# Halving y once in the token stage, with a DMA transpose on the way out and a transposing load on the way into the experts

**Profiler page.** How to read it: one execution, slowest core, us unless ns; L and a number is a source line. 1 busy time by engine, 2 the same in 40 slices (tenths; PEclk the granted TensorE clock), 3 DMA queues, 4 the chain that set the end, 5 groups by cost and what they waited for, 6 DMA issues and landing times.

```text
span 489.2 us, 10704 instructions
## 1 busy us (share of the span) xinstructions
PE 391.3 (80%) x2531; PEld 271.8 (56%) x2532; DVE 277.9 (57%) x899; ACT 235.7 (48%) x490; POOL 168.3 (34%) x170
## 2 busy tenths in 40 slices
PE   5053799999999406298887999999999999999932
PEld 3032588777887202165554666666666666666522
DVE  1377678888885685467876444444544454443420
ACT  2120576776665526367675434444444444344420
POOL 2032438777765511134462221222122212212211
PEclk9657799999999756779999999999999999999986
DMA  8826367767765149933453665565566556557571
GB/s 244 249 73 225 86 212 262 262 232 235 249 233 173 43 109 318 367 68 61 91 86 70 108 110 99 88 118 105 87 103 112 101 88 113 107 89 100 105 78 13
DMA packets 91132, 69.35 MB, mean 142 GB/s; under 512 B 70683, under 2 KB 85932, under 8 KB 90616
## 3 DMA queue, kind: packets, MB, share of 16 engines
q1 hardware_dynamic: 82498, 55.35, 43.3%
q0 software_dynamic: 8032, 13.15, 14.2%
q10 hardware_dynamic: 576, 0.53, 0.4%
HBM read 42.24 MB, written 12.36 MB: 112 GB/s over the span
## 4 chain that ended last, share of the span: by engine, by line
PE 52%; DMA 12%; issue 11%; POOL 10%; DVE 7%; SPq 4%; ACT 2%; POOLq 0%; DVEq 0%; ACTq 0%
PE bank L1275 15%; PE bank L1276 15%; PE bank L1277 15%; DMA w_all<-in_x 6%; POOL routed_rows L533 4%; DMA both<-routed_rows 3%; DMA both<-both 2%; PE bank L1199 2%; POOL both L492 2%; PE bank L1284 2%; DVE both L1067 1%; POOL r_y L497 1%; POOL q_ L497 1%; DVE w_all L994 1%; POOL pw_idx L489 1%
## 5 line engine op out<-in xcount | busy, mean ns | idle before, releaser
L1275 PE MATMUL bank<-w_all,both 128*128 x576 | 175.7, 311 | 19.6 <-issue 13.2
L1276 PE MATMUL bank<-w_all,both 128*128 x576 | 177.2, 311 | 0.0
L1277 PE MATMUL bank<-w_all,both 128*128 x576 | 175.2, 310 | 0.0
L554 POOL DMA_INDIRECT out_rows<-both,tok x36 | 57.0, 1583 | 189.7 <-DVE both L1083 178.1
L1275 PEld LDWEIGHTS bank<-w_all,both 128*128 128x128 f16 x576 | 57.1, 99 | 51.6 <-issue 27.8
L696 ACT CAST both<-both 128x512 f16<-128x512 f32 x72 | 40.7, 565 | 86.6 <-DVE both L1062 68.0
L1067 DVE TENSOR_TENSOR both<-both 128x512 bf16<-128x512 f32 x72 | 50.6, 703 | 54.7 <-ACT both L696 54.7
L1062 DVE TENSOR_TENSOR both<-both,bank 128x512 f32<-128x512 f32 x72 | 44.3, 615 | 57.6 <-PE bank L1277 57.3
L1277 PEld LDWEIGHTS bank<-w_all,both 128*128 128x128 bf16 x576 | 57.2, 99 | 27.5 <-issue 1.7
L1276 PEld LDWEIGHTS bank<-w_all,both 128*128 128x128 f16 x576 | 57.1, 99 | 26.8 <-issue 1.7
L689 ACT ACTIVATE both<-bank 128x512 f32<-128x512 f32 x72 | 38.9, 540 | 48.4 <-PE bank L1277 48.4
(11 more groups left out here) (150 smaller groups left out, 485.2 us busy)
## 6 DMA issues: line engine op xcount, KB each, us to landing
w_all<-in_w_exp SPq DMA_DIRECT2D x16, 1008.0 KB, 5.3
w_all<-in_w_exp SPq DMA_DIRECT2D x2, 2688.0 KB, 18.2
both<-routed_rows SPq DMA_DIRECT2D x38, 129.0 KB, 2.1
both<-in_x_t SPq DMA_DIRECT2D x16, 128.0 KB, 2.5
w_all<-in_w_in SPq DMA_DIRECT2D x1, 1536.0 KB, 17.8
w_all<-in_x SPq DMA_DIRECT2D x1, 1536.0 KB, 27.1
both<-both SPq DMA_TRANSPOSE x72, 3.3
w_all<-in_c_w SPq DMA_DIRECT2D x1, 768.0 KB
```

Of the source, the lines that this page charges most:

```text
L554: nc.gpsimd.indirect_dma_start(out, bass.IndirectOffsetOnAxis(ap=tok[t.parity][:, 0:1], axis=0), yo[:, t.parity, :], None, compute_op=ALU. ...
L1275: mm(o, x_hi, w(w_hi, 0), start=first, stop=False)
L1276: mm(o, x_hi, w(w_lo, 1), start=False, stop=False)
L1277: return mm(o, x_lo, w(w_hi, 0), start=False, stop=last)
```

**Timings so far.**

| | before |
|---|---|
| median of 3 executions | 489.49 us (489.04 to 491.52) |
| profiled execution | 491.07 us, its span 489.2 us |
| granted TensorE clock, mean | 0.913 |
| PE busy | 391.3 us (80%) |
| DVE busy | 277.9 us (57%) |
| ACT busy | 235.7 us (48%) |
| POOL busy | 168.3 us (34%) |
| DMA queue q1 (SyncE and ScalarE) | 55.35 MB, 43.3% of 16 engines |

**Task.**

```python
cat = concat([w[0]*h, w[1]*t, w[2]*m, w[3]*n, w[4]*r, w[5]*s], axis=-1)
y = layernorm(silu(cat @ int_W1 + int_b1) @ int_W2 + int_b2) * int_g + int_be

probs = softmax(einsum('th,eh->te', y, w_gate))
topw, topi = top_k(probs, 2)
topw = topw / sum(topw)
g = einsum('th,eih->eti', y, w1)      # E=8, I=896, H=256
u = einsum('th,eih->eti', y, w3)
out = einsum('eti,ehi->eth', silu(g) * u, w2)
result = x + sum over the two chosen experts of topw * out
```

**Patch.** In the token stage y, already transposed and with gain and bias, is split into a float16 and a bfloat16 half (round_y on ScalarE, rest_of_y on VectorE) into y_split. SyncE turns both halves with one DMA transpose into the first copy in y_rows, and ScalarE makes the second copy from it, one step later than the two copies were made before. In the expert stage the load of a tile is itself a DMA transpose from DRAM, which writes the halves where the matmuls read them; the routing weight and the token number come with a second, small load. TensorE's flip, ScalarE's affine and cast and VectorE's subtraction for each expert tile are gone. yn has one buffer in place of two, and the load waits for the last matmul that reads the buffer in place of the flip.

```diff
@@ -32,6 +32,7 @@
+WIDE = ROW + 6
...
@@ -207,8 +206,9 @@
         an0 = share(D)
         an = share(2 * D).rearrange("p (b d) -> p b d", b=2)
         cat = share(2 * 6 * P).rearrange("p (b c t) -> p b c t", b=2, t=P)
-        yn = share(2 * D).rearrange("p (b d) -> p b d", b=2)
-        y_rows = share(2 * K * ROW).rearrange("p (b k r) -> p b k r", b=2, k=K)
+        yn = share(D)
+        y_split = share(D)
+        y_rows = share(2 * K * WIDE).rearrange("p (b k r) -> p b k r", b=2, k=K)
         st_a = sb("st_a", [P, 10])
         r_a = sb("r_a", [P, 1])
         st_y = sb("st_y", [P, 10])
...
@@ -246,9 +246,6 @@
 
 
         used[0] = 0
-        xs = share(2 * ROW).rearrange("p (b r) -> p b r", b=2)
-        xf = share(D)
-        share(-used[0] % 8)
         xsp = share(2 * D).rearrange("p (b d) -> p b d", b=2)
         width = [(c1 - c0) * P for c0, c1 in HALF]
         sg = [share(n) for n in width]
...
@@ -422,7 +420,24 @@
                 sp.dma_start(w_all[:, bass.ds(t.at(PIECE, SHIFT * I), PIECE)],
                              a["w_exp"][:, bass.ds(t.at(PIECE), PIECE)]).then_inc(s_early[t.parity], 16)
 
-            pipeline(sp, load_tile, 0, NTOK, 2, 0)
+            def turn_y(i):
+
+                sp.wait_ge(ylo_done, i.at(1, 1))
+                sp.sem_inc(relay_s, 1)
+                if not i.is_first(2):
+                    sp.wait_ge(s_scat[i.parity], i.pair * (16 * K))
+                sp.sem_inc(relay_s, 1)
+                sp.dma_start_transpose(
+                    y_rows[:, i.parity, 0, 0:D].bitcast(BF16).rearrange("p (c f) -> p c f", f=P),
+                    y_split.bitcast(BF16)).then_inc(s_turn, 16)
+
+            def step(t):
+                if t.inside(NTOK):
+                    load_tile(t)
+                if t.plus(-3).inside(NTOK):
+                    turn_y(t.plus(-3))
+
+            pipeline(sp, step, 0, NTOK + 3, 4, 3)
 
 
             sp.wait_ge(s_row, 32)
...
@@ -439,10 +454,14 @@
                 row = sp.value_load(tile_row[0:1, bass.ds(t.at(), 1)], min_val=0, max_val=E * REGION)
                 if not t.is_first(2):
 
-                    sp.wait_ge(flip_x, t.at(1, -1))
+                    sp.wait_ge(u_mm[1], t.at(1, -1))
                     sp.wait_ge(meta_step, t.at(2, -2))
                     sp.sem_inc(relay_s, 1)
-                sp.dma_start(xs[:, t.parity, :], routed[bass.ds(row, P), :]).then_inc(s_xs[t.parity], 16)
+                rows = routed[bass.ds(row, P), :]
+                sp.dma_start_transpose(
+                    xsp[:, t.parity].bitcast(BF16).rearrange("p (c t) -> p c t", t=P),
+                    rows[:, 0:D].bitcast(BF16)).then_inc(s_xs[t.parity], 16)
+                sp.dma_start(meta_x[:, t.parity], rows[:, D:ROW]).then_inc(s_meta[t.parity], 16)
 
             load_xs(Tile(0, 0))
             load_xs(Tile(0, 1))
...
@@ -532,7 +551,7 @@
                 for k in range(K):
                     nc.gpsimd.indirect_dma_start(
                         routed, bass.IndirectOffsetOnAxis(ap=slot[i.parity][:, k:k + 1], axis=0),
-                        y_rows[:, i.parity, k, :], None).then_inc(s_scat[i.parity], 16)
+                        y_rows[:, i.parity, k, 0:ROW], None).then_inc(s_scat[i.parity], 16)
 
             root_a(Tile(0, 0))
             pool.wait_ge(pro_v, VARX2)
...
@@ -630,19 +650,21 @@
                     act.wait_ge(s1t_mm, i.at())
                 nc.scalar.activation(s1, bank[3][:, 0:D], ACT.Silu).then_inc(silu_done, 1)
 
+            def round_y(i):
+                act.wait_ge(yt_done, i.at(2, 2))
+                if not i.is_first():
+                    act.wait_ge(s_turn, i.at(16))
+                nc.scalar.copy(y_split.bitcast(F16)[:, 0:D], y_t.rearrange("p c t -> p (c t)")).then_inc(yhi_done, 1)
+
             def norm_y(i):
                 act.wait_ge(nmy_done, i.at(1, 1))
-                if not i.is_first(2):
-                    act.wait_ge(yt_mm, i.at(1, -1))
-                nc.scalar.activation(yn[:, i.parity, :], bank[5][:, 0:D], ACT.Identity, bias=nm_y[:], scale=r_y[:]).then_inc(yn_done, 1)
+                if not i.is_first():
+                    act.wait_ge(yt_mm, i.at())
+                nc.scalar.activation(yn, bank[5][:, 0:D], ACT.Identity, bias=nm_y[:], scale=r_y[:]).then_inc(yn_done, 1)
 
             def copy_rows(i):
-                act.wait_ge(yn_done, i.at(1, 1))
-                if not i.is_first(2):
-                    act.wait_ge(s_scat[i.parity], i.pair * (16 * K))
-                for k in range(K):
-                    last = nc.scalar.copy(y_rows[:, i.parity, k, 0:D], yn[:, i.parity, :])
-                last.then_inc(row_step, 1)
+                act.wait_ge(s_turn, i.at(16, 16))
+                nc.scalar.copy(y_rows[:, i.parity, 1, 0:D], y_rows[:, i.parity, 0, 0:D]).then_inc(row_step, 1)
 
             norm_x(Tile(0, 0))
             norm_x(Tile(0, 1))
@@ -674,10 +696,10 @@
                     for lag, work in works:
                         if n.plus(lag).inside(NTOK):
                             work(n.plus(lag))
-                alive((0, copy_gates), (-2, copy_s1), (-3, affine_y), (2, norm_x))
+                alive((0, copy_gates), (-2, copy_s1), (-3, affine_y), (-3, round_y), (2, norm_x))
                 for u in units_in_step(n):
                     round_unit(u)
-                alive((1, norm_a), (-3, copy_rows), (-1, silu_1), (-2, norm_y))
+                alive((1, norm_a), (-4, copy_rows), (-1, silu_1), (-2, norm_y))
 
             pipeline(act, step, 0, NTOK + 4, HEAD, TAIL)
 
...
@@ -695,22 +717,6 @@
                     act.wait_ge(s_ht[h], t.at(16))
                 nc.scalar.copy(hsp[h].bitcast(F16)[:, 0:n], hh[h]).then_inc(hi_done[h], 1)
 
-            def affine_xs(t):
-
-                act.wait_ge(flip_x, t.at(1, 1))
-                if not t.is_first():
-                    act.wait_ge(xlo_done, t.at())
-                for f in range(DC):
-                    cols = slice(f * P, (f + 1) * P)
-                    nc.scalar.activation(xf[:, cols], bank[7][:, cols], ACT.Identity, bias=ln_gb[:, 1, f:f + 1],
-                                         scale=ln_gb[:, 0, f:f + 1]).then_inc(xst_done, 1)
-
-            def round_xs(t):
-                act.wait_ge(xst_done, t.at(2, 2))
-                if not t.is_first(2):
-                    act.wait_ge(u_mm[1], t.at(1, -1))
-                nc.scalar.copy(xsp[:, t.parity].bitcast(F16)[:, 0:D], xf).then_inc(xhi_done, 1)
-
             def expert_step(t):
                 units = iter(units_beside(t))
 
...
@@ -734,11 +737,7 @@
             for u in units_left[:SHIFT]:
                 round_unit(u)
             pad_regions(act, 1)
-            for u in units_left[SHIFT:-4]:
-                round_unit(u)
-            affine_xs(Tile(0, 0))
-            round_xs(Tile(0, 0))
-            for u in units_left[-4:]:
+            for u in units_left[SHIFT:]:
                 round_unit(u)
             pipeline(act, expert_step, 0, LEAST, BESIDE + 1, 0)
             tiles_needed(act, tile_count(act), expert_step)
...
@@ -931,6 +928,11 @@
                 nc.vector.tensor_copy(y_rows[:, i.parity, :, D + 1],
                                       token_id[:, bass.ds(i.at(), 1)].broadcast_to([P, K])).then_inc(id_step, 1)
 
+            def rest_of_y(i):
+                dve.wait_ge(yhi_done, i.at(1, 1))
+                nc.vector.tensor_tensor(y_split.bitcast(BF16)[:, D:2 * D], y_t.rearrange("p c t -> p (c t)"),
+                                        y_split.bitcast(F16)[:, 0:D], ALU.subtract).then_inc(ylo_done, 1)
+
             def route(i):
 
                 def w(n):
@@ -998,7 +1000,7 @@
                 def alive(*work):
                     return [f(n.plus(lag)) for lag, f in work if n.plus(lag).inside(NTOK)]
                 side_by_side(*alive((1, affine_a), (-4, slots)))
-                alive((0, gain), (1, bias_a), (-3, number_rows))
+                alive((0, gain), (1, bias_a), (-3, number_rows), (-3, rest_of_y))
                 side_by_side(*alive((-2, stats_y), (-3, route)))
                 alive((-2, bias_y))
                 for u in units_in_step(n.plus(-1)):
...
@@ -1072,8 +1068,10 @@
                 p = t.parity
                 if not t.is_first(2):
                     dve.wait_ge(s_add, t.at(16, -16))
-                nc.vector.tensor_copy(tok[p][:], xs[:, p, D + 1:D + 2]).then_inc(meta_step, 1)
-                nc.vector.tensor_copy(weight[:, p:p + 1], xs[:, p, D:D + 1]).then_inc(meta_step, 1)
+                dve.wait_ge(s_meta[p], t.pair * 16 + 16)
+                dve.sem_inc(relay_v, 1)
+                nc.vector.tensor_copy(tok[p][:], meta_x[:, p, 1:2]).then_inc(meta_step, 1)
+                nc.vector.tensor_copy(weight[:, p:p + 1], meta_x[:, p, 0:1]).then_inc(meta_step, 1)
 
             def weigh(t):
 
...
@@ -1276,20 +1271,12 @@
                 mm(o, x_hi, w(w_lo, 1), start=False, stop=False)
                 return mm(o, x_lo, w(w_hi, 0), start=False, stop=last)
 
-            def flip_in(t):
```

(34 more changed lines are left out.)

**Predicted.** The prediction took a loop through ScalarE's copy and GpSimd's scatters to bound the token stage and TensorE the expert stage: 489.5 + 18 - 8 - 3 - 2 = 494.5 us, range 480 to 507 us.

**After the run.** New time over old: 1.1088, so slower.

The changed kernel takes 544.44 us (median of 4, 542.47 to 544.99) where the kernel before takes 490.50 us beside it (median of 4): a ratio of 1.1088, with a 95% interval of 1.1053 to 1.1123. It was forecast at 494.5 us, within 480 to 507 us.

What follows compares the result with a forecast made beforehand.

Steps and rivals of the forecast that it cites:

- The forecast for the token stage: Token stage: copy_rows behind norm_a makes the scatter wait, closing a loop; about 1.3 us in some 14 steps, +18 us.
- the DMA transpose of y lands off the path: Token stage: the DMA transpose of y should land within the following step, off the path; no time was added for it.
- TensorE limits the expert stage: Expert stage: TensorE is the limit, so dropping two input flips saves 0.22 us a tile over 36 tiles, -8 us.
- its two smaller terms: Expert stage: about -3 us from the third tile's load, and perhaps -2 us from lighter ScalarE and VectorE work.
- about 3 us for the third tile's load: Expert stage: TensorE no longer waits for the third tile's load; the other half of gate_up goes first, about -3 us.
- 2 us for lighter ScalarE and VectorE work: Expert stage: lighter ScalarE and VectorE work among the remaining weight splits may bring another -2 us.
- the first tile's dropped flip and split would be offset by a slower load: First expert tile: saving its flip and split was set against a slower transposing load, with no term in the sum.
- slack in GpSimd's loop: Token stage rival: earlier norm_a leaves slack, only 0.3 us a step lost, near 481 us; faster by over 0.5% got 0.27.

**Why the prediction was wrong.**

**What happened.** The change cost 54 us, because it put work in front of what the slowest loop of each stage was waiting for. In the token stage, the copy that GpSimd's scatter needs moved behind ScalarE's norm_a of the same step; that place alone, put into the old kernel without any split or transpose, made it 519.1 us from 489.5 us. In the expert stage, SyncE now issues a transposing load (1.22 us) and a small one (0.43 us) ahead of the two transposes that the down products wait for; with those two transposes issued first, the changed kernel fell from 544.4 to 518.3 us. With both orders mended it took 496.8 us.

**The forecast for the token stage: the copy, now behind norm_a in the step of its scatter, closes a loop with the scatters, the root and norm_y, and costs 1.3 us in each of some 14 steps, +18 us.** The mechanism was right and the size was short. Ten steps grew from a mean of 6.90 to 8.79 us, +1.89 us each. The term that was mis-sized is the gap between the end of the copy and the scatter: 0.2 us was taken from a scatter that had not had to wait for anything, and a scatter that waits for the copy starts 0.81 to 0.89 us after the copy's end, in every step of the changed kernel but the last. With 0.86 in place of 0.2 the sum gives 1.3 + 0.66 = 1.96 us. (The step of 7.3 us that the forecast started from is the longer of two kinds, 7.3 and 6.4 us, whose mean is 6.90 us; its sum does not use it.) The first scatter was late by 4.2 us and the last five steps lost another 6.3 us, so the stage lost 29.4 us.

**The forecast that the DMA transpose of y lands off the path.** It did. ScalarE was seen waiting for it once, 2.8 us for the last tile, and moving the copy ahead of norm_a, with the transpose kept, brought the step to 7.22 us.

**The forecast that TensorE limits the expert stage, so that its dropped flips give back 0.22 us a tile, 8 us in all.** This is the step that failed, and the larger error: with its two smaller terms the stage was to gain 13 us, and it lost 21 us. TensorE was busy for 149.1 of 150 us before (from 310 to 460 us), but a loop beside it had little room: scatter-add of two tiles back (an indirect DMA by GpSimd that adds a tile's rows to the output), VectorE's copy of the metadata that waits for it, SyncE's tile load, the transposes of the hidden activations, the down products, the next scatter-add. Before, the metadata copy started 4.12 us after a scatter-add's start (333.75 and 337.87 us), and scatter-adds land 3.8 us after it at the median, so about 0.3 us were to spare there. In the changed kernel the loop reads, for one turn of two tiles: scatter-add at 387.34 us, metadata copy at 391.94 us after a wait for its landing, load at 392.35 us, first transpose at 394.47 us, second near 395.9 us, scatter-add at 402.49 us, which is 15.2 us (the mean is 15.6 us) where two tiles took 14.2 us before. The diff was costed as TensorE and ScalarE work, and the issue times of SyncE were left out: the load's issue grew from 0.35 to 1.22 us, and a second one of 0.43 us came behind it. Three loads of 8 bytes at that place in the old kernel, 1.08 us more of issue and next to no data, raised the tile from 7.10 to 7.75 us and the time from 491.7 to 514.3 us, while the changed kernel with only the activations' transposes issued first, which moves all the data of the change, takes 7.21 us a tile. Nor did the dropped flips give back their 8 us once both orders were mended: from the sixth scatter-add to the last it took 218.5 us, as before the change.

The Trainium skill's page "DMA: Bandwidth & Descriptors" says under "Issuing engines are not separate DMA queues" that the sequencer's time to initiate a DMA "is usually small relative to the DMA itself". Here it is not small: 1.22 us of issue for a transposing load that lands 2.7 us (median) after the start of its issue. The Trainium skill's page "Advanced Engine Details and Errata" says under "X-Bar Transpose (TRN2)" that transposing DMAs are as fast as regular ones; the traces do not quite agree: from the start of its issue the transposing load lands after 2.7 us at the median, the plain load of the same rows after 2.1 us, and the issue itself takes 1.22 us against 0.35 us.

**The forecast of about 3 us for the third tile's load, which no longer holds up TensorE's other products, and 2 us for lighter ScalarE and VectorE work.** Neither was seen in the changed kernel: the first six scatter-adds span 47.3 us where they spanned 46.8 us. With both orders mended they span 43.9 us, 2.9 us less than before, but the old kernel with only its copies made late has 45.5 us there too, so how much of it is this term is not shown. That the first tile's dropped flip and split would be offset by a slower load fits within 0.9 us: from the last tile's first scatter to the first scatter-add it is 44.2 us, and 43.3 us before.

**The other way out that was named, slack in GpSimd's loop so that only 0.3 us a step is lost.** It did not come: 1.89 us a step were lost, and the scatter waited for the copy in every step but the last.

What stays open: how the 0.7 us a tile divides between SyncE's issue time, the later landing of the scatter-add (4.4 us at the median, 3.8 before) and that of the turned halves (3.6 us, 3.3 before); by which way the three small loads' issue time came back to SyncE in the old kernel, where nothing was seen waiting for the scatter-add; and the 7.3 us left with both orders mended, which lie in the token stage. There the scatter still starts within 1.03 us of the end of a copy that was made 3.7 us or more ahead of it before the change, and GpSimd still waits 3.2 to 3.6 us for it in four of the last five steps, which points at the copy's being a step late; the added cast, subtraction and turn were not taken out to test it. The granted TensorE clock from 50 to 150 us fell from 0.97 to 0.88, and is 0.97 again with the copy moved ahead of norm_a; from norm_y at 126.12 us to the copy's end at 131.30 us ScalarE works without a wait for TensorE, so the lower clock does not lengthen that stretch. In the last five steps ScalarE does wait for TensorE, and there the clock's part was not separated.

**What to carry to other kernels.**

Cost the queue that issues DMAs like any engine: list what stands ahead of the issue that a later product waits for, with each issue's own time, and ask how much room the loop through it has; an engine that is 99% busy does not show that a loop beside it is slack. When a step is moved to another place in an in-order engine's program, look at what now stands ahead of it, and not only at its own length; and where a start that was free becomes a wait, take the gap from a row that waits.

**What the runs showed of the hardware.**

- Issuing a transposing DMA load of a 128-row tile took SyncE 1.22 us, the plain load of the same rows 0.35 us, an 8-byte-a-row load 0.43 us and a load of 8 bytes in all 0.25 us (medians). From the start of their issue the first two landed after 2.7 and 2.1 us.
- A scatter on GpSimd that waited for ScalarE's copy started 0.81 to 0.89 us after the copy's end; one that found everything ready started 0.19 to 0.41 us after the instruction before it. The wait need not be for another engine: in the same trace the gathers that wait for GpSimd's own copy of their index start 0.87 us after it.
- TensorE's side reads the next tile's expert number into a register in 0.31 us (median). Before the change no gap was seen at nearly all tiles (0.8 us of idle time in 150 us); with the turned halves late, a gap of 0.2 to 1.1 us with no named cause stood ahead of each tile's first product, and it went at every second tile when the read of that tile was moved ahead of the down products.
